# Attention scores written with even and odd keys apart by VectorE, instead of being reordered by the exponential

**Profiler page.** The page is one execution under the profiler, slowest core; times in us unless marked ns, Lnnn a source line. Parts: engine busy times, 40 slices in busy tenths (PEclk is TensorE's granted clock), DMA queues, the critical chain, the costliest instruction groups (busy, mean ns, idle before and its releaser), DMA issues.

```text
span 3439.7 us, 53689 instructions; the slowest of 8 cores (3426.0 to 3439.7 us)
## 1 busy us (share of the span) xinstructions
PE 3291.8 (96%) x18856; PEld 1756.0 (51%) x18856; DVE 2301.9 (67%) x4580; ACT 1089.0 (32%) x1365; POOL 119.8 (3%) x106
## 2 busy tenths in 40 slices
PE   6999989999988999899999999999999999999997
PEld 2776756666665555444444444444444444444443
DVE  2565679998988776456766666555576667655557
ACT  0000029999988766511111110000011111100113
POOL 0000000000011111100000000000000000000000
PEclk9999999999999999999999999999999999999998
DMA  9724227877676744684323231321132222211114
GB/s 164 131 54 76 56 50 124 134 131 123 129 132 121 154 101 117 116 226 131 92 94 93 93 89 37 89 62 62 62 110 89 92 80 87 78 51 37 62 37 178
DMA packets 409416, 339.28 MB, mean 99 GB/s; under 512 B 321856, under 2 KB 332224, under 8 KB 399296
## 3 DMA queue, kind: packets, MB, share of 16 engines
q1 hardware_dynamic: 401280, 298.08, 35.0%
q0 software_dynamic: 7872, 37.75, 7.0%
HBM read 238.13 MB, written 71.43 MB: 90 GB/s over the span
## 4 chain that ended last, share of the span: by engine, by line
PE 87%; DVE 4%; issue 4%; DMA 3%; ACT 1%; DVEq 0%; POOL 0%; ACTq 0%; SPq 0%; POOLq 0%
PE ps L606 35%; PE ps L621 16%; PE ps L417 7%; PE ps L447 6%; PE ps L530 4%; PE ps L558 3%; PE ps L412 3%; PE ps L406 3%; PE ps L474 3%; DVE Sbig L848 3%; PE ps L490 3%; PE ps L518 1%; DMA Td1h<-Pbig 1%; PE ps L533 1%; DMA wk<-wk_in 1%
## 5 line engine op out<-in xcount | busy, mean ns | idle before, releaser
L606 PE MATMUL ps<-x2T,dec 128*128 128x512 bf16 x5504 | 1190.0, 379 | 2.8 <-DVE yst L1048 2.8
L606 PEld LDWEIGHTS ps<-x2T,dec 128*128 128x128 bf16 x5504 | 538.9, 98 | 653.7 <-issue 5.5
L621 PE MATMUL ps<-dec,hT 128*128 128x512 bf16 x2592 | 563.0, 379 | 8.6 <-DVE hT L1031 3.2
L848 DVE TENSOR_SCALAR_CACHE_REDUCE Sbig<-ps 128x1024 f32<-128x1024 f32 (+3 forms) x464 | 500.6, 1121 | 43.3 <-PE ps L447 25.6
L447 PE MATMUL ps<-K,Qt 128*128 128x512 bf16 (+2 forms) x1264 | 377.1, 367 | 50.5 <-DVE Sbig L848 37.5
L621 PEld LDWEIGHTS ps<-dec,hT 128*128 128x128 bf16 x2592 | 252.9, 98 | 318.7 <-issue 18.3
L911 DVE TENSOR_SCALAR dec<-X 128x512 uint16<-128x512 uint16 x792 | 182.9, 287 | 310.5 <-PE ps L621 201.6
L755 ACT ACTIVATE sil<-ps 128x512 f32<-128x512 f32 x176 | 95.6, 595 | 840.4 <-PE ps L606 835.6
L923 DVE TENSOR_TENSOR dec<-dec,X 128x2048 bf16<-128x2048 f16 x264 | 323.5, 1225 | 28.5 <-DVE dec L921 1.4
L668 ACT ACTIVATE Pbig<-Sbig,mneg 128x4096 bf16<-128x4096 f32 (+13 forms) x96 | 305.6, 3184 | 19.9 <-DMA Td1h<-Pbig 10.9
L530 PE MATMUL ps<-PTs,V 128*128 128x256 bf16 (+3 forms) x1208 | 291.8, 309 | 20.4 <-ACT Oraw L681 8.9
(11 more groups left out here) (106 smaller groups left out, 2889.5 us busy)
## 6 DMA issues: line engine op xcount, KB each, us to landing
X<-units_in SPq DMA_DIRECT2D x264, 256.0 KB, 2.7
Rsb<-rd SPq DMA_DIRECT2D x64, 256.0 KB, 4.9
xs<-x_in POOLq DMA_DIRECT2D x7, 2048.0 KB, 19.8
wq<-wq_in POOLq DMA_DIRECT2D x4, 2048.0 KB, 83.8
qd<-Qst SPq DMA_DIRECT2D x64, 128.0 KB, 1.8
Qt<-qd SPq DMA_DIRECT2D x16, 512.0 KB, 7.1
ond<-Ost SPq DMA_DIRECT2D x16, 512.0 KB, 5.1
wo<-wo_in POOLq DMA_DIRECT2D x16, 512.0 KB, 35.5
```

Of the source, the lines that this page charges most:

```text
L606: ins = te.matmul(bank(4 * (m % 2) + 2 * up + half), wt[:, n, 128 * b:128 * b + 128], x2T[:, 4 * n + b, 512 * half:512 * half + 512], star ...
L621: ins = te.matmul(bank(tt), hT[:, 11 * n + b, 128 * tt:128 * tt + 128], wt[:, n, :], start=(b == 0 and n == 0), stop=(b == 10 and n == 3))
L848: v.tensor_scalar(S_row(s)[:, 1024 * e:1024 * e + wid], sbuf2(n)[:, :wid], -SCALE, None, ALU.mult, ALU.min, accum_out=mm[:, s % 4, e:e + 1 ...
```

**Timings so far.**

| | before |
|---|---|
| median of 3 runs | 3465.03 us |
| lowest and highest | 3463.81, 3490.0 us |
| profiled execution, slowest core | 3439.7 us |
| all cores of it | 3426.0 to 3439.7 us |
| PE busy | 3291.8 us (96%) |
| DVE busy | 2301.9 us (67%) |
| ACT busy | 1089.0 us (32%) |

**Reference program.**

```python
# x: [4, 4096, 2048]; 16 heads of 128, 4 key/value heads
q = rope(x @ Wq.T); k = rope(x @ Wk.T); v = x @ Wv.T
scores = einsum('bhqd,bhkd->bhqk', q, k) * 128 ** -0.5
scores = where(iq >= ik - 128, scores, -inf)
out = einsum('bhqk,bhkd->bhqd', softmax(scores), v)
x = layernorm(x + out @ Wo.T)
# FFN with FP4 weights (expanded on chip), silu(gate) * up, rms, second layernorm
h = silu(x @ w_gate.T) * (x @ w_up.T)
y = h @ w_down.T
x = layernorm(x + y / sqrt(mean(y * y) + 1e-6))
```

**Modification.** VectorE writes the chunks of the rows that the DMA turns through a destination pattern that puts even keys in the first half and odd keys in the second half of each group of 256. Its source is read in order, and neighbouring elements land 128 words apart. The exponential then reads and writes every row in order. Nothing else changes.

```diff
-                if mine:
-
-                    src = S_row(s)[:, :b].rearrange("p (g j t) -> p g t j", t=2, j=128)
-                    dst = P_row(s)[:, :b].rearrange("p (g t j) -> p g t j", t=2, j=128)
-                else:
-                    src, dst = S_row(s)[:, :b], P_row(s)[:, :b]
-                sc.activation(dst, src, AF.Exp,
+                sc.activation(P_row(s)[:, :b], S_row(s)[:, :b], AF.Exp,
                               bias=mneg[:, s % 4:s % 4 + 1], scale=-1.0,
                               accum_out=lp[:, u % 2, hh:hh + 1]).then_inc(aE, 1)
...
                         v.wait_ge(tQK, n + 1)
-                        v.tensor_scalar(S_row(s)[:, 1024 * e:1024 * e + wid],
-                                        sbuf2(n)[:, :wid], -SCALE, None, ALU.mult, ALU.min,
+                        dst, src = S_row(s)[:, 1024 * e:1024 * e + wid], sbuf2(n)[:, :wid]
+                        if by_dma(u, hh):
+                            dst = dst.rearrange("p (g t j) -> p g j t", t=2, j=128)
+                            src = src.rearrange("p (g j t) -> p g j t", t=2, j=128)
+                        v.tensor_scalar(dst, src, -SCALE, None, ALU.mult, ALU.min,
                                         accum_out=mm[:, s % 4, e:e + 1]).then_inc(vS, 1)
```

**Predicted.** It took TensorE, ScalarE and VectorE, all nearly full between 490 and 1062 us, to bound the kernel. Hopped writes of 137 us, less some 20 absorbed by VectorE's waits, put 117 on 3465: about 3580 us, range 3454 to 3640.

**After the run.**

| | before | changed |
|---|---|---|
| median of 6 runs | 3485.06 us | 3618.12 us |
| lowest run | 3463.81 us | 3604.99 us |
| ratio to before, 95% interval | | 1.04 (1.0377 to 1.0424) |
| VectorE busy | 2301.9 us | 2446.6 us |

In some runs of either kernel the cores of one die ran at a lower granted clock and took longer; the medians hold these runs, and the ratio leaves them out. On 3465 us it stands for about 139 us.

A forecast was written before the change was run, and what follows sets the result against it.

The forecast's parts named there:

- Slower, by about 115 us: Whole kernel: 3465 us plus 117 us on the path, about 3580; slower by over 1% given 0.62.
- The price of a hopped element: VectorE's write of 219,136 elements hopping 512 bytes: six tenths of a 1.04 ns slot each, 137 us, bounded by nothing and 228.
- What idle time would absorb: VectorE's waits on others, about 36 us between 490 and 1062 us: some 20 us of them absorb the new work.
- ScalarE's relief: Exponentials of 64 rows no longer read with a two-word step: some 16 us less ScalarE work, 5 to 12 could show.
- The way to the other side: VectorE's hopped write costs nothing, shorter exponentials give 8 us back: 3457 us, within 1%; chance about one in three.

**Why the prediction was right, and which of its steps missed.**

The main cause: VectorE's hopped write of 219,136 fp32 elements takes about 0.65 ns more for each, 142 us in all, on an engine that had little idle time to give. In the profiled executions the attention stage with these rows grew by 131 us on a core that grew by 132 us in all: VectorE was busy 145 us more in it and idle 13 us less. With the reordering left out the kernel took 0.9978 (0.9937 to 1.002) of the time before; with plain work of about the same length in place of the hops, 1.0363 (1.0291 to 1.0436).

- **Slower, by about 115 us.** The forecast was 3580 us from 3465, and the measured ratio of 1.04 (1.0377 to 1.0424) makes about 139 us. The direction and the way were right: the change lengthens VectorE, and TensorE waits for the score buffers. TensorE's waits for VectorE in that stage went from 36 to 151 us.
- **The price of a hopped element.** It was put at six tenths of an element time, 137 us, between nothing and 228 us. The trace gives chunks of 1024 starting 1.79 to 1.83 us apart against 1.15, that is some 142 us; with some 4 us at the ends of the rows VectorE's busy time grew by 145. The size was close, but no measurement stood behind the six tenths, so the closeness is in part luck. Of the reason given, that every element hops and hops far, the distance was wrong: hops of up to 2 KB at every word cost the same as hops of 512 bytes (longest chunk 1999 ns against 2002), and hops after every second word cost nothing (1227 ns). The Trainium skill, "Vector Engine (DVE) Microarchitecture Reference", section "Measured stream behaviour on trn2" (the SBUF access granule), states that a port keeps its full rate when words come in adjacent pairs that start on an 8-byte boundary, and that any hop between the pairs is free; the two runs agree. Its figures, 1.71 ns per column with the destination hopping 4 KiB at every element against 1.054 with everything in order, differ by 0.66 ns, and the trace's 0.65 agrees.
- **What idle time would absorb.** This term of the sum missed. VectorE's waits for other engines, 36 us before, were to take up 20 us of the new work. On the core whose stage grew by 131 us VectorE's whole idle time in it, short gaps included, went from 54.2 to 40.8 us and so took up 13: 145 less 13 is that growth but for rounding. The 117 us of the forecast was short by these 7 and by 8 on VectorE's added work.
- **From 131 to 139 us.** Over the eight cores the stage took 572 to 578 us before and 708 to 712 us after, so it grew by 131 to 139 us, in the median by 134. The interval of the ratio makes 131 to 147 us, so no second cause is needed for the rest. TensorE's granted clock is lower too, on average 0.95 of 2.4 GHz over the stage on one core against 0.99 before, but it is 0.95 as well with the plain extra work in place of the hops, so the hopped write is not needed for the dip. What the lower clock costs by itself is not shown.
- **ScalarE's relief.** It was put at 16 us of work, of which 5 to 12 could show, and the sum took none of it off. The work fell as computed (4015 to 3709 ns for 4096 elements), but no gain is resolved in the time: without any reordering the kernel is at 0.9978 (0.9937 to 1.002), and with the reordering on VectorE's read at 0.9998 (0.997 to 1.0026). The lower ends of these intervals stand for 22 and 10 us, so a gain of a few us is not ruled out. The waits show where the relief went: without any reordering ScalarE's waits for VectorE's minima and for the transposes grew from 21 to 34 us on one core, while VectorE's waits for ScalarE fell only from 10 to 8.
- **The way to the other side.** That the write costs nothing because only two streams alternate was given one chance in three. The write to two alternating streams was free only where each got two adjacent words at a time (longest chunk 1227 ns against 1999 with one).

**What to carry to other kernels.**

When a reordering must be put somewhere, ask which access gets the step, and not only which engine: the same even and odd split cost 0.65 ns per fp32 element on VectorE's SBUF write, 0.07 on ScalarE's SBUF read, and nothing on VectorE's PSUM read, where the kernel took 0.9998 of the time before. In this stage, where three engines were 90% busy or more, 16 us of work taken from one brought nothing that could be told from noise, and of 145 us added to another 131 were paid; count the waits of the engine that gets new work, and do not expect them to absorb it. A write that kept two adjacent words together hopped at the plain pace.

**What the runs showed of the hardware that was not expected.**

- VectorE read fp32 scores from PSUM with a step of 8 bytes at its plain pace: no chunk of 1024 took over 1226 ns, against 1227 in order. ScalarE's read of SBUF with the same step took 4015 ns for 4096 elements against 3709 in order, 8% more.
- The hopped write cost the same at 512 bytes and at up to 2 KB (longest chunk 2002 and 1999 ns), and runs of two words made it free (1227 ns).
- Reading out the accumulated minimum after a hopped chunk took 0.14 to 0.17 us in the stretch of the trace that was read, against 0.08 after an ordinary one. Within a row it overlaps the next chunk and costs nothing further. At the end of a row the minimum starts 0.26 us after the read-out's start instead of 0.19, some 4 us over the 64 rows.
